# The scan of the attention masks: from GpSimd to ScalarE, with GpSimd's outer product after the normalised rows

**Profiler page.** The page is one execution under the profiler, slowest core; times in us unless marked ns, Lnnn a source line. Parts: engine busy times, 40 slices in busy tenths (PEclk is TensorE's granted clock), DMA queues, the critical chain, the costliest instruction groups (busy, mean ns, idle before and its releaser), DMA issues.

```text
span 2924.6 us, 46199 instructions
## 1 busy us (share of the span) xinstructions
PE 2296.2 (79%) x15361; PEld 761.6 (26%) x15361; DVE 2212.5 (76%) x3450; ACT 1615.6 (55%) x3793; POOL 1231.3 (42%) x1055
## 2 busy tenths in 40 slices
PE   3567557675439888888888888888888888888886
PEld 1233233233212222222222222222222222222221
DVE  2798888998458777777777777777777777777780
ACT  1212222122103777677777677777677777677776
POOL 7765554663052433343433343433343433343411
PEclk9777778787656999999999999999999999999998
DMA  5424555354354333333333333333333333343310
GB/s 154 113 74 73 98 99 101 85 86 63 52 122 125 100 111 100 102 115 102 109 112 98 103 116 101 110 111 95 106 116 99 111 112 94 106 117 97 92 41 5
DMA packets 170724, 287.12 MB, mean 98 GB/s; under 512 B 83684, under 2 KB 110294, under 8 KB 168310
## 3 DMA queue, kind: packets, MB, share of 16 engines
q1 hardware_dynamic: 152224, 195.57, 28.2%
q0 software_dynamic: 15840, 84.29, 9.4%
q10 hardware_dynamic: 2422, 4.30, 0.4%
HBM read 200.03 MB, written 84.07 MB: 97 GB/s over the span
## 4 chain that ended last, share of the span: by engine, by line
PE 51%; ACT 13%; issue 4%; DVE 3%; DMA 0%; ACTq 0%; SPq 0%; POOL 0%; POOLq 0%; DVEq 0%
PE ps_o L1309 20%; PE ps_b L1295 15%; ACT probs L1490 12%; PE ps_m L1212 6%; PE ps_a L1247 4%; DVE mx L1527 2%; PE ps_a L1240 2%; PE ps_m L1267 1%; PE ps_m L1279 1%; PE ps_m L1223 1%; PE ps_m L1274 1%; PE ps_m L1259 0%; DVE kst L1511 0%; DMA k_blocks<-kp 0%; ACTq L87 0%
## 5 line engine op out<-in xcount | busy, mean ns | idle before, releaser
L1527 DVE TENSOR_REDUCE mx<-ps_a 128x1 f32<-128x482 f32 (+1 forms) x2496 | 1512.7, 653 | 452.7 <-PE ps_a L1247 443.9
L1490 ACT ACTIVATE probs<-ps_b 128x400 f32<-128x400 f32 (+1 forms) x3072 | 1306.9, 511 | 289.6 <-PE ps_b L1295 286.8
L1295 PE MATMUL ps_b<-qst,kst 51*128 51x400 bf16 x3072 | 778.0, 337 | 232.5 <-ACT probs L1490 214.0
L1247 PE MATMUL ps_a<-kst,qst 48*128 48x482 bf16 (+1 forms) x2304 | 719.7, 377 | 20.6 <-DMA kst<-k_blocks 13.4
L1309 PE MATMUL ps_o<-probs,v 128*9 128x400 f32 x6144 | 660.7, 503 | 0.0
L1295 PEld LDWEIGHTS ps_b<-qst,kst 51*128 51x128 bf16 x3072 | 219.5, 94 | 875.1 <-ACT probs L1490 772.4
L1247 PEld LDWEIGHTS ps_a<-kst,qst 48*128 48x128 bf16 x2304 | 177.7, 94 | 214.0 <-DVE mx L1527 161.9
L984 POOL CAST max<-rowmax 128x13 bf16<-128x13 f32 x64 | 12.7, 198 | 512.9 <-DVE rowmax L1534 512.9
L994 POOL DMA_DIRECT2D ctx_t<-in_ctx_t x31 | 24.5, 791 | 414.5 <-PE ps_m L1212 414.5
L1212 PE MATMUL ps_m<-ctx_t,wkv 128*128 128x482 f32 x360 | 195.2, 624 | 0.0
L1434 ACT ACTIVATE kvt<-ps_m,bkv 128x482 f32<-128x482 f32 (+1 forms) x90 | 59.7, 663 | 217.8 <-PE ps_m L1212 217.8
(11 more groups left out here) (168 smaller groups left out, 2550.6 us busy)
## 6 DMA issues: line engine op xcount, KB each, us to landing
ctx_t<-in_ctx_t POOLq DMA_DIRECT2D x32, 1444.0 KB, 8.3
k_blocks<-kp SPq DMA_DIRECT2D x192, 180.5 KB
kst<-k_blocks SPq DMA_DIRECT2D x128, 270.8 KB
mask<-mp_dram SPq DMA_DIRECT2D x96, 287.7 KB
mp_dram<-mp SPq DMA_DIRECT2D x32, 846.1 KB
vb<-v_dram SPq DMA_DIRECT2D x128, 200.0 KB, 4.8
ctx_t<-in_mask POOLq DMA_DIRECT2D x38, 475.0 KB, 4.5
mask<-in_mask POOLq DMA_DIRECT2D x32, 564.1 KB, 4.9
```

The costliest lines, as they stand in the source:

```text
L1247: mm = nc.tensor.matmul(dst, qst[i][rows, u % 2, t * P:(t + 1) * P], kst[i][rows, u % 2, s0:s0 + n], start=True, stop=not masked, skip_gro ...
L1295: mm = nc.tensor.matmul(dst[:, 0:QC], kst[i][side, u % 2, keys], qst[i][side, u % 2, :], start=True, stop=not masked, skip_group_check=True)
L1490: nc.scalar.activation(probs[s % 2][0:rows, u, :], ps_b[0:rows, (HK * s + k) % RING, 0:QC], ACT.Exp)\
L1527: nc.vector.tensor_reduce(mx[j][:, tile, chunk:chunk + 1], ps_a[:, step % RING, 0:n], AX, ALU.max)\
```

**Timings so far.**

| | before |
|---|---|
| median of 3 runs (lowest to highest) | 2940.48 us (2939.92 to 2943.87) |
| the profiled execution: its time, its span | 2926.39 us, 2924.6 us |
| busy in the span: TensorE, VectorE, ScalarE, GpSimd | 2296.2, 2212.5, 1615.6, 1231.3 us |
| busy from 432 to 504 us: TensorE, VectorE, ScalarE, GpSimd | 50.04, 63.73, 18.13, 37.88 us |
| GpSimd L297, L299 (mask scan) | 38 x 3.297 us, 38 x 2.641 us |
| mask chunks: issue to landing | 4.5 us for 475 KB |

**Task.**

```python
# layer 0, per sequence
xn = ln(x);  sx = shift(xn) - xn
x5 = xn + sx * (maa_stack + tanh((xn + sx*maa_x) @ maa_w1) @ maa_w2)   # 5 mixes
w, r, k, v, g = decay(x5[1]), x5[3] @ Wr, x5[0] @ Wk, x5[2] @ Wv, silu(x5[4] @ Wg)
a = k outer v                                    # per head 8 x 8
out_t = r_t . (u * a_t + s_t);  s_{t+1} = a_t + w_t * s_t
x = x + (group_norm(out) * g) @ Wo
xn2 = ln(x);  x = x + sigmoid(mix_r(xn2) @ fWr) * (relu(mix_k(xn2) @ fWk)**2 @ fWv)
# layer 1
scores = q @ k / sqrt(8) + mask;  y = ln(softmax(scores) @ v @ Wo + bo + x)
```

**Change tried.** ScalarE takes the chunks, now 25 of 128 x 1444: three times in a turn it runs `Abs` over a chunk in place, with the row sums accumulated into one column of `seen`, and issues the load of the chunk after the next. GpSimd compares the 25 columns with zero at the end. GpSimd's outer product waits until all four row blocks of the group before are normalised (`xh2_ready`).

```diff
-SCAN = 950
+SCAN = 1444
...
# GpSimd
-            def scan(n):
-                pool.wait_ge(scan_in[n % 2], 16 * (n // 2 + 1))
-                pool.wait_ge(early.scanned, n + 1)
-                nc.gpsimd.tensor_scalar(early.chunk[n % 2], early.chunk[n % 2], 0.0, None, ALU.is_equal).then_inc(early.compared, 1)
-                pool.wait_ge(early.compared, n + 1)
-                nc.gpsimd.tensor_tensor(early.seen, early.seen, early.chunk[n % 2], ALU.mult).then_inc(early.scanned, 1)
...
             def turn(e, f, s, m):
-                scan_two()
                 if f is not None:
                     for n in range(3):
                         add_token(f, n)
-                scan_two()
...
+                    if s is not None:
+                        pool.wait_ge(S["xh2_ready"], s * 4 + 4)
                     outer(pool, nc.gpsimd, f, 1)
...
+            pool.wait_ge(early.scanned, SCANS)
+            nc.gpsimd.tensor_scalar(early.zeros[:, :], early.seen[:, :], 0.0, None, ALU.is_equal).then_inc(early.counted, 1)
...
# ScalarE
+            def load_scan(n):
+                act.dma_start(early.ctx_t[:, n % 2, :], flat_mask[n]).then_inc(early.scan_in[n % 2], 16)
+            load_scan(0)
+            load_scan(1)
+            def scan():
+                n = next(todo, None)
+                if n is not None:
+                    chunk = early.ctx_t[:, n % 2, :]
+                    act.wait_ge(early.scan_in[n % 2], 16 * (n // 2 + 1))
+                    nc.scalar.activation(chunk, chunk, ACT.Abs, accum_out=early.seen[:, n:n + 1]).then_inc(early.scanned, 1)
+                    act.wait_ge(early.scanned, n + 1)
+                    if n + 2 < SCANS:
+                        load_scan(n + 2)
...
             def turn(e, f, s, m):
+                scan()
                 if f is not None:
                     wait(act, S["mix_done"], f * 10)
...
                     nc.scalar.activation(d1[:, :], front_b[0][0:DLORA, 0:T], ACT.Tanh).then_inc(S["d1_act"], 1)
+                scan()
                 if m is not None:
...
                     nc.scalar.activation(gv[:, :], chan_b[0][:, 0:L], ACT.Sqrt, bias=eps[:, :]).then_inc(S["gv_ready"], 1)
+                scan()
                 if m is not None:
```

More of the change, by code:

```diff
@@ L196, in build_rwkv @@
             qr_ready qm_ready ql_ready x2_out q_out turn""".split()}
-        scan_in = early.scan_in
         ENTRY = [(vec[:, :, :], d["vec"]), (ident[:, :], d["ident"])]
@@ L286, in _ @@
             pool.wait_ge(S["half_set"], 1)
-            flat_mask = d["mask"].rearrange("b o l s -> (b o l s)").rearrange("(n p c) -> n p c", p=P, c=SCAN)
-            def load_scan(n):
-                pool.dma_start(early.chunk[n % 2], flat_mask[n]).then_inc(scan_in[n % 2], 16)
-            def scan(n):
-                pool.wait_ge(scan_in[n % 2], 16 * (n // 2 + 1))
-                pool.wait_ge(early.scanned, n + 1)
-                nc.gpsimd.tensor_scalar(early.chunk[n % 2], early.chunk[n % 2], 0.0, None, ALU.is_equal).then_inc(early.compared, 1)
-                pool.wait_ge(early.compared, n + 1)
-                nc.gpsimd.tensor_tensor(early.seen, early.seen, early.chunk[n % 2], ALU.mult).then_inc(early.scanned, 1)
[L300 to L313, removed]
             def rsqrt(i, g):
@@ L545, in _ @@
             act.wait_ge(S["eps_set"], 1)
+            flat_mask = d["mask"].rearrange("b o l s -> (b o l s)").rearrange("(n p c) -> n p c", p=P, c=SCAN)
+            def load_scan(n):
+                act.dma_start(early.ctx_t[:, n % 2, :], flat_mask[n]).then_inc(early.scan_in[n % 2], 16)
+            load_scan(0)
+            load_scan(1)
+            todo = iter(range(SCANS))
+            def scan():
[7 more added lines that the diff above has]
+                        load_scan(n + 2)
             def squares(g, c):
@@ L654, in _ @@
             over_groups(act, turn)
+            assert next(todo, None) is None
         @block.vector
@@ L1282, in count_zeros @@
             def count_zeros():
-                nc.tensor.matmul(ps_m[0:1, 0:SCAN // 2], ones[:, :], early.zeros[:, :], start=True, stop=True)\
+                nc.tensor.matmul(ps_m[0:1, 0:SCANS], ones[:, :], early.zeros[:, :], start=True, stop=True)\
                     .then_inc(S["count_done"], 1)
@@ L1317, in _ @@
                     keys_values(0, chunk, c, ps_a[:, chunk, :])
-            pe.wait_ge(early.scanned, SCANS + 2)
+            pe.wait_ge(early.counted, 1)
             pe.wait_ge(S["pool_set"], ONES_SET)
@@ L1576, in mask_flag @@
                 dve.wait_ge(S["count_done"], 1)
-                nc.vector.tensor_reduce(flag[:, :], ps_m[0:1, 0:SCAN // 2], AX, ALU.min).then_inc(S["flag_ready"], 1)
+                nc.vector.tensor_reduce(flag[:, :], ps_m[0:1, 0:SCANS], AX, ALU.min).then_inc(S["flag_ready"], 1)
             mask_flag()
@@ L1627, in __init__ @@
         self.ctx_t = ctx.enter_context(nc.sbuf_tensor("ctx_t", [P, CH, S2], F32))
-        scratch = self.ctx_t[:, :, :].rearrange("p c s -> p (c s)")
-        self.seen, *self.chunk = [scratch[:, i * SCAN:(i + 1) * SCAN] for i in range(3)]
-        self.zeros = ctx.enter_context(nc.sbuf_tensor("zeros", [P, SCAN // 2], BF16))
+        self.seen = ctx.enter_context(nc.sbuf_tensor("seen", [P, SCANS], F32))
+        self.zeros = ctx.enter_context(nc.sbuf_tensor("zeros", [P, SCANS], BF16))
         self.loaded = ctx.enter_context(nc.semaphore("early_loaded"))
@@ L1633, in __init__ @@
         self.ctx_in = ctx.enter_context(nc.semaphore("ctx_in"))
-        self.compared = ctx.enter_context(nc.semaphore("compared"))
+        self.counted = ctx.enter_context(nc.semaphore("counted"))
         self.scanned = ctx.enter_context(nc.semaphore("scanned"))
```

**Forecast.** The prediction took VectorE to bound the first stage, with the attention stage of over 2,000 us unchanged. Seven turns of about 9 us (63 us) plus 7 us at the start gave 70 us, so 2870 us, between 2832 and 2902.

**Effect.** The kernel now needs 3.4% less time.

The kernel takes 2844.71 us (median of 4 runs, 2835.87 to 2847.32) where the kernel before takes 2942.18 us beside it: 0.9662 of it, with a 95% interval from 0.9637 to 0.9686. That is 97.5 us less.

What follows compares the result with a forecast made beforehand.

Steps and rivals of the forecast that it cites:

- VectorE sets the pace of the first stage: First stage: VectorE is busy 63.73 of 72 us, so the change can win time that VectorE loses to GpSimd.
- The outer product's stall moves to the token shift: End of a turn: about 10.9 us freed at the normalisations, mostly lost again at token shift and channel-mix inputs; net about 4 us.
- 4 us in the middle of the turn: Later in the turn: recurrence scans (9.95 us with mask scans, 7.23 without) and receptance product (5.04, 3.49) win 4 us.
- 1 us in small operations: Later in the turn, once mask scans disappear beside VectorE's work: perhaps 1 us more in small operations.
- About 9 us a turn for the three together: First stage: about 9 us won in each of seven turns, making 63 us.
- 7 us at the start: Start: VectorE's 23.18 us wait for a reciprocal root goes, but ScalarE scans three chunks before writing transposed rows; 7 us won.
- ScalarE's scan hides: Turns: ScalarE is busy 18.13 of 72 us, so three scans of one to two microseconds per turn should hide.
- The way to slower: Each turn: ScalarE waits for an unlanded mask load, delaying the mixing's tanh by over 9 us; about 2960 us; slower 0.02.
- The sum: Whole kernel: 63 us from seven turns and 7 at the start, attention stage unchanged; 70 us won, 2870 us.

**Why the prediction was right, and where its sizes fell short.**

The main cause of the gain is that GpSimd no longer scans masks beside VectorE. With the scan on ScalarE and the outer product left as early as before, the kernel took 2836.9 us, 0.966 of the kernel before, just as the full change (2844.7 us, 0.966); with the new order alone it took 2922.3 us (0.995). The later outer product that the change's title speaks of is worth 1.9 us a turn while GpSimd scans (87.08 us for 88.97). Once GpSimd does not scan, no worth shows: 78.12 us a turn with the product early and 77.91 with it late, where single turns of both kernels spread from 76 to 81 us.

How GpSimd's work reaches VectorE shows most plainly at the outer product: VectorE stands still for the whole of it. With the scan moved and the product left early, four normalisations of 1.4 us took 8.34 us when an outer product of 6.92 us had started 0.3 us after the first of them; 1.4 and 6.92 make 8.3. The Trainium skill, "SBUF — State Buffer", section "Who interferes with whom", states this as an exclusive lock on a pair of ports that the two share, held for the whole instruction, and that issue order decides who waits. On the lock the trace agrees, with those three numbers. On the order it does not, if the starts of the two records are taken for it: the normalisation that had started first is the one that stood still, for 7.37 us instead of 0.41.

- **VectorE sets the pace of the first stage, and time lost to GpSimd is what can be won.** Right: VectorE's 3450 instructions took 89 us less without one of them being changed, and the start of the attention stage moved by 95.9 us.
- **The outer product's stall moves to the token shift, so 4 of the 10.9 us freed at the normalised rows remain.** Right in mechanism and nearly in size: two operations of the shift went to 7.7 us, and from the normalised rows to the next mixing a turn wins 5.1 us (25.21 to 20.11).
- **4 us in the middle of the turn, where scans on GpSimd had stretched the recurrence and the product.** Right: 4.3 us (18.52 to 14.25 between the readouts).
- **1 us in small operations.** Right: 0.8 us, in two additions ahead of the first readout that fell from 2.23 to 1.46 us.
- **About 9 us a turn for the three together.** A turn won 11.1 us over six turns, and 78.7 us were won over the seven turns between the first and the last outer product where the sum had 63. The three terms make 10.2 us of the 11.1. The other 0.9 us lie behind the second readout, where VectorE waits for TensorE and the time follows TensorE's granted clock: of the matmuls there, one pair took 0.94 us at a clock of 1.00 and 1.70 us at 0.50, the longer time in four of six turns before and in two after. The sum had no term for this, and no run shows whether the change has a part in it, so these 6 us in seven turns are luck as far as is known.
- **7 us at the start.** The most mis-sized term: 15.0 us. That VectorE's wait of 23 us for a reciprocal root would go, and that ScalarE's three chunks behind the weights take a part back, was right. VectorE's first normalised rows came 21.1 us earlier, and the chunks took back only 6.4 of these, where a win of 7 leaves them 14: the three scans were over at 25 us, and ScalarE wrote the transposed rows from 25.5 us on instead of 40.2. With the scans kept on GpSimd and only left out of its first turn, the first outer product came 10.2 us earlier, although the first tokens landed 9.7 us later in that execution, which shows that the wait delayed the start. The 15.0 are of one execution: with the scan moved and the product early, where the instructions up to there are the same, the first outer product came 18.4 us earlier than before the change. Sixteen matmuls of a projection took 5.64 us there and 7.44 us in the changed kernel, at a granted clock of 1.00 and 0.83 from 30 to 50 us.
- **ScalarE's scan hides.** Right, within the spread of single turns: with no mask read at all they took 78.2 us in the mean, with the scan on ScalarE 78.1.
- **The way to slower, a mask load that ScalarE waits for in each turn.** It did not occur: after the first 30 us no instruction of ScalarE in the first stage waited for a mask chunk.
- **The sum.** 70 us forecast, 97.5 measured, of which the profiled executions show 95.9 before the attention stage. Above the forecast 8 us lie at the start, 16 in the turns (6 of them the luck with TensorE's clock) and 2 in the last turns, for which the sum had nothing. The large misses fell on the same side; 2844.7 us lies inside the range from 2832 to 2902, towards its low end.

**What to carry to other kernels.**

Before moving a wait so that GpSimd's long instruction no longer overlaps one statement of VectorE, look at what VectorE does next: if that stands still beside GpSimd too, the stall only changes its line. Here the normalisations fell from 12.22 to 1.38 us and the token shift rose to 7.73. What helped was taking the work off GpSimd altogether, to an engine with slack: ScalarE did it in 25 instructions of 1.4 us, and no cost shows in the turns. And read a turn's gain between fixed statements of the engine that sets the pace, not at the one statement where the stall was seen.

**What was not expected of the hardware.**

GpSimd's outer product did not get its turn at once. In the changed kernel its record starts at 446.83 us and lasts 8.58 us instead of 6.92. One operation of VectorE that reads two SBUF operands had begun 0.16 us earlier, and two more (1.05 us together) followed it without delay; only the next stood still. The extra 1.66 us is about the time until the last of the three ended, so two instructions of VectorE passed the waiting one of GpSimd. Five of the eight outer products show it. In the first turn with normalised rows for the channel mix VectorE had been idle for 0.32 us; there the product took 6.94 us, and it was VectorE's next two operations that stood still (7.61 us).

With the product left early it was the other way round: the first normalisation, which started 0.31 us before the product, stood still for it. Two small copies of GpSimd had started 0.01 us before that normalisation, and the product followed them without a gap. All these rows fit one reading, that an engine keeps its turn while its operations follow each other without a gap; no run tests it.

The turns of the changed kernel are not equal, though their instructions are: 76.0, 77.5, 76.6, 80.5, 76.3 and 80.7 us, where those before lie between 88.7 and 89.4. In the long ones TensorE's granted clock is lower. The windows of a long and a short turn (the mean granted clock is the third number from the end):

```profile
364.85:445.37 80.52, 59.27 (x227) 30.62 (x226) 68.19 (x82) 26.08 (x47) 23.84 (x21) 0.79 0.66 108
445.37:521.62 76.25, 54.01 (x227) 28.78 (x226) 68.19 (x81) 26.11 (x47) 23.83 (x21) 0.84 0.53 99
```

VectorE is busy for the same 68.19 us in both. The same eight matmuls of a projection, in TensorE's timeline, at a mean granted clock of 0.56, most of it at the lower level of 1.2 GHz, and at 1.00, the level of 2.4 GHz:

```profile
428.59 5.17 PE L357 MATMUL bank<-x,w 128*128 128x400 f32 x8
...
507.06 2.95 PE L357 MATMUL bank<-x,w 128*128 128x400 f32 x8
```

TensorE had waited 6.0 us for VectorE until 6.7 us before the slow projection, and 7.7 us until 5.6 us before the fast one, so the longer idle time is not what made the projection slow. What tells the two apart was not found.
